# Four graph layers on one core: level 2 of the neighbour lists spills into the packed slots

## What was changed

Level 2 is served in 6 blocks instead of 7, and 52 lanes of it go to the packed slots; the other spills get smaller shares (level 7 76 instead of 88, level 4 34 instead of 48, level 6 14 instead of 24, and so on), 12 spills instead of 11. Direct gathers are 33 a group instead of 34. The blocks of a group are placed in the order `ORDER`, so that the sorted block 5 (five levels) stands second and belongs to the late batch; the late batch is two blocks with 5 + 2 gathers instead of three with 3 + 3 + 2. The top part, which is gathered first, is four blocks (`FIRST = 4`) instead of three. The row numbers in the tables follow the new order, with five small VectorE instructions more a group.

```diff
-SERVED = [8, 8, 7, 5, 3, 2, 1]
+SERVED = [8, 8, 6, 5, 3, 2, 1]
-SPILL = [(7, 88, 0, 0), (8, 40, 0, 88),
-         (9, 20, 1, 0), (10, 8, 1, 20), (11, 6, 1, 28), (12, 4, 1, 34), (13, 4, 1, 38), (14, 4, 1, 42), (15, 4, 1, 46),
-         (4, 48, 1, 50), (6, 24, 1, 98)]
+SPILL = [(7, 76, 0, 0), (8, 38, 1, 0),
+         (9, 20, 1, 38), (10, 8, 1, 58), (11, 4, 1, 66), (12, 4, 1, 70), (13, 2, 1, 74), (14, 2, 1, 76), (15, 2, 1, 78),
+         (2, 52, 0, 76), (4, 34, 1, 80), (6, 14, 1, 114)]
-DEPTH = [sum(n > GT - 1 - c for n in SERVED) for c in range(GT)]
-RUNS = [(7, 8), (6, 7), (5, 6), (3, 5), (1, 3), (0, 1)]
+ORDER = [0, 5, 1, 2, 3, 4, 6, 7]
+DEPTH = [sum(n > GT - 1 - ORDER[c] for n in SERVED) for c in range(GT)]
+RUNS = [(7, 8), (6, 7), (4, 6), (3, 4), (2, 3), (1, 2), (0, 1)]
-CUT = 3
-FIRST = 5
+CUT = 2
+FIRST = 4
...
-    return GT - 1 - served(k)
+    return ORDER.index(GT - 1 - served(k))
...
-AT = {0: 0, 5: 1, 6: 2, 7: 3, 1: 4, 2: 5, 3: 6, 4: 7}
-SPANS = {(0, GT): [(0, 4), (4, 8)], (CUT, GT): [(1, 4), (6, 8)], (0, CUT): [(0, 1), (4, 6)]}
+AT = {4: 0, 5: 1, 6: 2, 7: 3, 0: 4, 1: 5, 2: 6, 3: 7}
+SPANS = {(0, GT): [(0, 4), (4, 8)], (CUT, GT): [(0, 4), (6, 8)], (0, CUT): [(4, 6)]}
...
-        OWN_AT = {3: 0, 4: 1, 5: 2, 6: 3, 7: 4, 0: 5, 1: 6, 2: 7}
+        OWN_AT = {2: 0, 3: 1, 4: 2, 5: 3, 6: 4, 7: 5, 0: 6, 1: 7}
...
-                        last = mm(ps_perm[:, c, :], sel[:, t, c * P:(c + 1) * P], data[:, g * GT + t, :], start=(t == 0), stop=(t == GT - 1))
+                        last = mm(ps_perm[:, c, :], sel[:, t, ORDER[c] * P:(ORDER[c] + 1) * P], data[:, g * GT + t, :], start=(t == 0), stop=(t == GT - 1))
...
-                do(V.scalar_tensor_tensor(ranked[:, t0:t0 + GT, F], pos_i[:, 1, :], float(1 - P * T), ranked[:, t0:t0 + GT, F], ALU.mult, ALU.add))
+                do(V.tensor_scalar(moved[:, 0, :], pos_i[:, 1, :], 5.0, -5.0, ALU.is_equal, ALU.mult))
+                do(V.tensor_scalar(moved[:, 1, :], pos_i[:, 1, :], 5.0, -1.0, ALU.is_gt, ALU.mult))
+                do(V.tensor_scalar_min(moved[:, 2, :], pos_i[:, 1, :], 1.0))
+                do(V.scalar_tensor_tensor(ranked[:, t0:t0 + GT, F], pos_i[:, 1, :], float(1 - P * T), ranked[:, t0:t0 + GT, F], ALU.mult, ALU.add)); after()
+                do(V.tensor_tensor(moved[:, 0, :], moved[:, 0, :], moved[:, 1, :], ALU.add))
+                do(V.tensor_tensor(ranked[:, t0:t0 + GT, F], ranked[:, t0:t0 + GT, F], moved[:, 2, :], ALU.add)); after()
+                do(V.tensor_tensor(ranked[:, t0:t0 + GT, F], ranked[:, t0:t0 + GT, F], moved[:, 0, :], ALU.add))
...
-                for c, n in ((0, 1), (1, 2), (3, 2), (5, 3)):
+                for c, n in ((0, 1), (1, 1), (2, 2), (4, 4)):
```

More of the change, by code:

```diff
@@ L250, in gnn_kernel @@
         pos_i = sb("pos_i", [P, 2, GT], I32)
+        moved = sb("moved", [P, 3, GT], F32)
         index = sb("index", [P, G, GT, DIRECT], I32)
@@ L937, in add_runs @@
                         rows = got[:, FIRST_SLOT[first]:FIRST_SLOT[first] + n * depth, 0:F].rearrange("p (c k) f -> p c k f", c=n)
-                        opens = (first, end) in (runs(lo, hi)[0], (3, 5)) if lo else whole is None
+                        opens = (first, end) in (runs(lo, hi)[0], (3, 4)) if lo else whole is None and first == 1
                         late = layer > 0 and hi_all < GT
-                        if late:
-                            opens = first == 1
-                        closes = lo == 0 and (first == 0 and layer > 0 or first == 1 and not late)
+                        closes = first == 0 and layer > 0
                         for k in range(depth):
@@ L954, in sums @@
                             last = mm(ps_total(c), to_row[:, i, :], got[:, PACK_SLOT + SPILL[i][2], 0:F], start=False,
-                                      stop=(lo > 0 and c in (SPILLED[0], SPILLED[1]) and i == spilled[-1]))
+                                      stop=((c == SPILLED[1] or lo > 0 and c == SPILLED[0]) and i == spilled[-1]))
                     whole = lo == 0
@@ L1038, in _ @@
                         for t in range(GT):
-                            last = mm(ps_own(c)[:, 0, :], sel32[:, t, c * P:(c + 1) * P], ranked[:, g * GT + t, 0:F], start=(t == 0), stop=(t == GT - 1))
+                            last = mm(ps_own(c)[:, 0, :], sel32[:, t, ORDER[c] * P:(ORDER[c] + 1) * P], ranked[:, g * GT + t, 0:F], start=(t == 0), stop=(t == GT - 1))
                     last.then_inc(own_made, 1)
@@ L1454, in add_totals @@
                         last = V.tensor_tensor(y[:, at, 0:F], ps_total(c, n, hi < GT).rearrange("p (c f) -> p c f", f=F), own[:, at, 0:F], ALU.add)
-                        if (c, n) != ((5, 3) if hi == GT else (1, 2)):
+                        if (c, n) != ((4, 4) if hi == GT else (1, 1)):
                             do(last)
@@ L1537, in neighbour_max @@
                 dve.wait_ge(gathered_p[g], p_landed(layer))
-                indices(0, FIRST_SLOT[FIRST - 2])
+                indices(0, sum(DEPTH[FIRST:]))
                 indices(PACK_SLOT, PACK_SLOT + NPACK)
@@ L1548, in neighbour_max @@
                 dve.wait_ge(gathered_a[g], a_landed(layer))
-                indices(FIRST_SLOT[FIRST - 2], PACK_SLOT)
+                indices(sum(DEPTH[FIRST:]), PACK_SLOT)
                 for first, end in runs(CUT, FIRST):
```

## The computation

```python
x = _layernorm(x + _L0_gnn_ref(x, adj, L0_gnn_attn), axis=-1)        # softmax over neighbours of leaky_relu(s_i + s_j), times x
x = _layernorm(x + _L1_gnn_ref(x, adj), axis=-1)                     # max over neighbours
x = _layernorm(x + _L2_gnn_ref(x, adj), axis=-1)                     # max over neighbours
x = _layernorm(x + _L3_gnn_ref(x, adj, L3_gnn_W, L3_gnn_a), axis=-1) # as the first, on h = x @ W
```

## Baseline

| what | value |
|---|---|
| median time, 3 runs | 975.54 us (974.81 to 977.52) |
| profiled execution: time, span | 973.68 us, 972.0 us |
| busy: PE, VectorE, ScalarE, GpSimd | 456.5, 496.4, 245.4, 581.8 us |
| GpSimd gathers into `big` by `index` | 348, 979 ns each, 340.8 us |
| GpSimd gathers into `work` by `index` | 212, 946 ns each, 200.5 us |
| GpSimd gathers into `big` by `pack_index` | 12, 945 ns each, 11.3 us |
| idle of GpSimd before the first of these: all, of it "issue" | 210.6, 104.5 us |
| chain that ended last, by engine | POOL 38%, PE 22%, issue 16%, DVE 14%, DMA 8% |

### One profiled run, no edit

One profiled execution on the slowest core, in us unless ns is written; L12 is line 12 of the kernel. 1 busy time (PEld: TensorE's weight loads), 2 busy tenths in 40 slices (PEclk: granted clock), 3 DMA queues, 4 the chain that ended last, 5 costly groups with the idle time before them and its releaser, 6 DMA issues.

```text
span 972.0 us, 10391 instructions
## 1 busy us (share of the span) xinstructions
PE 456.5 (47%) x3676; PEld 388.8 (40%) x3688; DVE 496.4 (51%) x1645; ACT 245.4 (25%) x374; POOL 581.8 (60%) x662
## 2 busy tenths in 40 slices
PE   1546759839458556234526003221215005093857
PEld 0213428628447556234526002221215005093757
DVE  5449485894881633566675506153443013558171
ACT  5757555652110320001010101020202005142220
POOL 4203777377275007777777477777773777777750
PEclk9777969969669887657667655555555657596967
DMA  9999998952122002233232222222211222223220
GB/s 361 423 420 422 389 382 325 325 176 54 25 59 42 23 23 48 65 63 65 63 77 53 54 54 65 62 67 60 76 51 44 54 54 53 55 64 66 53 60 25
DMA packets 36983, 119.02 MB, mean 122 GB/s; under 512 B 10680, under 2 KB 22720, under 8 KB 32576
## 3 DMA queue, kind: packets, MB, share of 16 engines
q1 hardware_dynamic: 17664, 79.29, 20.7%
q0 software_dynamic: 18688, 38.83, 18.1%
q10 hardware_dynamic: 576, 0.20, 0.1%
HBM read 107.67 MB, written 10.60 MB: 122 GB/s over the span
## 4 chain that ended last, share of the span: by engine, by line
POOL 38%; PE 22%; issue 16%; DVE 14%; DMA 8%; ACT 2%; SPq 0%; ACTq 0%; DVEq 0%; POOLq 0%
POOL big L638 25%; POOL work L638 14%; PE bank L944 6%; DMA work<-in_adj_dram 5%; PE bank L977 4%; PE bank L1078 4%; PE bank L1007 2%; PE bank L861 2%; PE bank L954 2%; DMA big<-table,index 1%; DVE big L1335 1%; DVE sel_mem L1335 1%; DVE sel_mem L1253 1%; DVE moments L1466 1%; DVE sel_mem L1327 1%
## 5 line engine op out<-in xcount | busy, mean ns | idle before, releaser
L638 POOL DMA_INDIRECT big<-table,index x348 | 340.8, 979 | 210.6 <-issue 104.5
L638 POOL DMA_INDIRECT work<-table,index x212 | 200.5, 946 | 64.6 <-issue 64.6
L725 ACT ACTIVATE work<-work 128x4096 bf16<-128x4096 uint32 x32 | 115.6, 3614 | 66.9 <-PE bank L861 38.9
L1039 PE MATMUL bank<-ranked,sel_mem 128*128 128x128 f32 x512 | 66.6, 299 | 94.5 <-DVE sel_mem L1520 94.5
L710 ACT ACTIVATE deviation<-variance 128x5 f32<-128x5 f32 (+2 forms) x32 | 6.5, 204 | 401.5 <-DVE variance L1471 401.5
L1039 PEld LDWEIGHTS bank<-ranked,sel_mem 128*128 128x128 f32 x512 | 65.8, 214 | 95.5 <-DVE sel_mem L1520 95.5
L861 PE MATMUL bank<-work,fold_w 128*128 128x512 bf16 x244 | 72.9, 450 | 1.3 <-issue 0.9
L944 PE MATMUL bank<-big,shifts 128*128 128x128 f32 (+1 forms) x324 | 56.3, 337 | 19.1 <-ACT big L798 10.6
L920 PE MATMUL bank<-dst_parts,shifts_bf 128*128 128x3 bf16 x88 | 3.6, 167 | 129.5 <-DVE dst_parts L1166 129.5
L1530 DVE TENSOR_REDUCE big<-big 128x128 f32<-128x896 f32 (+5 forms) x24 | 31.2, 1299 | 60.5 <-DMA big<-table,index 60.1
L944 PEld LDWEIGHTS bank<-big,shifts 128*128 128x128 f32 x324 | 50.7, 223 | 21.4 <-issue 19.4
(11 more groups left out here) (242 smaller groups left out, 960.9 us busy)
## 6 DMA issues: line engine op xcount, KB each, us to landing
work<-in_adj_dram SPq DMA_DIRECT2D x32, 2048.0 KB, 11.9
big<-table,index POOLq DMA_INDIRECT x348, 2.5
work<-table,index POOLq DMA_INDIRECT x212, 2.6
table<-record SPq DMA_DIRECT2D x1, 2112.0 KB, 16.3
table<-ranked SPq DMA_DIRECT2D x8, 258.0 KB, 4.2
sel_mem<-in_x_dram SPq DMA_DIRECT2D x1, 2048.0 KB, 9.3
out_dram<-ranked SPq DMA_DIRECT2D x6, 256.0 KB, 2.7
table<-work SPq DMA_DIRECT2D x4, 325.0 KB, 2.4
```

What stands on the lines that cost most here:

```text
L638: pool.indirect_dma_start(out=got[:, slot, :], out_offset=None, in_=table, in_offset=bass.IndirectOffsetOnAxis(ap=ap, axis=0)).then_inc(la ...
L725: nc.scalar.activation(mask_buf[t % 2], adj_buf[t % 3].bitcast(U32), ACT.Copy, accum_out=row_sum[:, t:t + 1]).then_inc(masked, 1)
L1039: last = mm(ps_own(c)[:, 0, :], sel32[:, t, c * P:(c + 1) * P], ranked[:, g * GT + t, 0:F], start=(t == 0), stop=(t == GT - 1))
```

## On the chip

The kernel now needs 0.7% less time.

The changed kernel takes 967.98 us (median of 7 runs, 966.06 to 969.55) against 974.81 us of the kernel before in the same comparison (7 runs, 971.26 to 977.53): a ratio of 0.993, 95% interval 0.9907 to 0.9953. It is faster by 6.8 us; 12.5 us were forecast.

A forecast was written before the change was run, and what follows sets the result against it. The prediction took the three later layers to be bound by the number of gathers GpSimd issues. Savings of 10 + 1.7 + 1.7, about 13 us off 975.5, gave 962.5 us, range 958.5 to 968.

The forecast's parts named there:

- The main cause: All layers: 16 gathers fewer, 4 a layer; 10 us in second and third, 2.5 us in fourth, next to nothing in first.
- the order with its two-block late batch: Late batch of two blocks saves 0.4 us in second layer, 1.3 us in third; sixth early block costs 0.8 in fourth.
- The second layer: Second layer: all 4 removed gathers lie on the path at 1.25 us each, and the late batch takes 0.4 us less.
- The third layer: Third layer: all 4 removed gathers lie on the path at 1.25 us each; the shorter late batch saves 1.3 us.
- The strongest counter-case: VectorE, not the last gather, ends each layer, some 4 to 5 us a layer; about 977 us; within 0.3% given 0.04.
- The first layer: First layer: removed gathers save next to nothing, TensorE holds the last group; shorter late and longer early batch about cancel.
- the added rank arithmetic: First layer, VectorE: the added instructions fall into its wait for TensorE; no cost.
- The fourth layer: Fourth layer: chain leaves the gathers after two of four groups; 2.5 us saved, about 0.8 us given back, 1.7 us net.
- The mis-sized term: Fourth layer: the sixth block in the early batch gives back about 0.8 us before the last turn.

## Afterwards

### Why the prediction had the side right and about half of the gain missing

**The main cause holds: fewer gathers.** With the new order and the short late batch, but 36 gathers a group, the kernel took 977.8 us; with 35 gathers and the added spill 968.33 us on the same chip. The gathers are worth 9.5 us. The new order by itself was 2.8 us slower than before (977.8 against 974.96 us, ratio 1.0023, interval 1.0002 to 1.0045), and together that makes the measured 6.6 to 6.8 us. The forecast had 12.5 us for the gathers and a gain of 0.9 us for the order with its two-block late batch: it lost 3 us in the first of these parts and nearly 4 in the second. The measured 967.98 us lies at the very edge of the forecast range (958.5 to 968), inside by luck.

Each gather keeps GpSimd 0.94 us and comes every 1.25 us. The Trainium skill (DMA: Bandwidth & Descriptors, Latency and other measured facts) gives about 1 us to the first byte of a DMA that GpSimd issues, and puts it down to emitting the descriptors; the 0.94 us of the traces are close to it.

**The second layer came out as forecast, but only just.** Four gathers of 1.25 us and 0.4 us of tail were forecast, 5.4 us; the mean of two traces each went from 189.3 to 184.0 us. The reason given, that all four gathers lie on the path, held in the kernel before, and there was room for just these four. In the changed kernel VectorE and TensorE, which move each group's own rows to their sorted places, take 43.7 us from group to group, as long as 35 gathers, and the chain of the layer leaves the gathers after two of the four groups. A third trace of the same second layer shows the edge: its matmuls ran at a lower granted clock (0.82 to 0.84 of full speed instead of 0.86 to 0.89), this turn took 44.5 us, and the layer 186.9 us, a gain of 2.4 us.

**The third layer was the main failing step.** The prediction took all four gathers of this layer to lie on the path and the two-block late batch to save 1.3 us behind them, 6.3 us in all. (It speaks of two blocks fewer behind the last landing; with two blocks instead of three it is one.) The two traces each say 3.2 us (195.0 to 191.8). Two things were overlooked.
- The top part, which is gathered first, grew from 20 to 23 gathers, and six blocks instead of five are finished early. From its last gather the chain (spills, merges, six-block norm, transposes, 12 matmuls, copies) takes 31.8 us with 13 gathers behind and 32.3 to 32.6 us with 12. So in the last group the removed gather saves nothing; only the three groups before it pay, 3 x 1.25 = 3.75 us, and the longer chain, in part the added spill's, takes back 0.5 to 0.8 us.
- The shorter late batch was done early and then waited. ScalarE had the square root of its layer norm in the program behind the early batch's copies, 4.5 us after the variance was ready. With the root moved ahead the idle time before the fourth layer fell from 16.3 to 14.0 us and the kernel to 965.33 us; the same move in the kernel before changed nothing (ratio 1.0002).

The strongest counter-case, that VectorE's longer work on six blocks, not the last gather, would end the layers, was thus half right: in the changed kernel the second and the third layer do end on VectorE's and TensorE's work, but it cost 0 to 3 us a layer and not the 4 to 5 that it was priced at.

**The first layer was taken as even, and was 3.2 us longer** (367.1 to 370.4 us, means of two traces). Part of that is no effect of the change: in two executions of the same old code this layer's end differs by 2.6 us, because TensorE's granted clock was already high at 214 us in one and rose later in the other (mean 0.95 and 0.58 of full speed from 214 to 219 us). The rest, 1.4 to 2.4 us against the execution without the early clock, belongs to the new kernel as far as these traces go. Against that execution the new order with 36 gathers and without the added spill loses as much, 2.8 us in its one trace, so the order carries most of it. Most of it is there before the last group is gathered (262.2 to 263.6 us in four traces with the new order, 261.2 in that execution), so the last group's longer early batch is not the main reason; nor is the added rank arithmetic (six small VectorE instructions a group, not five), since it falls into VectorE's wait for TensorE, as the prediction said: before the last group that wait shrinks from 1.66 to 0.95 us. What does cost the time stays open.

**The fourth layer gave 0.4 us of the forecast 1.7 us.** The forecast was 2.5 us from two groups' gathers, less 0.8 us for the sixth block in the early batch. The landing of the second group did come 2.4 us sooner after the layer's start (86.3 instead of 88.8 us). The mis-sized term is the 0.8: from that landing to the last turn of the rows on TensorE the kernel before took 111.0 us and the changed one 113.1 (means of two traces each), 2.1 us more. These are the two ends in the changed kernel's chain; in the kernel before they are 838.48 and 949.40:

```profile
833.05 3.20 DMA big<-table,index
...
945.97 16.65 PE bank L1080 x128
```

### What to carry to other kernels

A removed item pays only where the queue it stood in is still what ends the stage: for each stage, look from which item the chain leaves the queue, and count only items ahead of it. Then compare what is left in the queue with the next longest chain of the stage: where the two are equal, as in the second layer here, further items would give nothing. When work is moved from a late batch to an early one, walk through every in-order engine and see whether the now early late batch stands there behind the longer early one. Compare two traces of the same code before a few microseconds of a stage are put down to a change.

### What the runs showed of the hardware that was not expected

The moment at which TensorE's granted clock goes from 1.2 to 2.4 GHz moves between executions of the same instructions: 26 matmuls of one group took 3.15 us in one trace (from 214 to 219 us the granted clock was 0.95 of full speed) and 5.16 us in another of the same code (0.58), and the end of the first layer moved by 2.6 us. The Trainium skill (TensorE: Matmul & The Clock Gate, Part 1: The HAM clock gate) says that the number of matmuls that run slowly at a kernel's start differs from run to run of one kernel; these traces show the like in the midst of a kernel.

The second layer has no slack left for such a shift. In two traces of the same second layer the 128 matmuls that move a group's own rows took 16.27, 16.53 and 16.79 us in the last three groups (granted clock 0.89, 0.87, 0.86), and 17.47, 17.17 and 17.12 us in the other (0.82, 0.84, 0.84). Those of the last group began at 518.38 us in the one and at 521.12 in the other, 2.7 us later, of which 0.9 us was there before the first of these three groups; GpSimd waited 9.39 and 12.51 us for the third layer.
